# Moving halves of two products and one split in the last rounds of a two-layer graph kernel

## The chip, the cores and the metric

The kernel runs on one core of a Trainium2 chip. The metric is the device time of one execution in microseconds (us). Lower is better. The profile is that of one execution by the hardware profiler; times in it count from the start of its span.

## The reference

32 graphs of 256 nodes with 256 features go through two layers with layer norms and residuals. The change lies in the last graphs' second layer:

```
h = relu(layernorm(x))                       # in the kernel h2
H = adj != 0 ; w = first row of adj
A(v) = D^-1 H B^-1 H^T v                     # twice: 256 -> 512 (W1) and 512 -> 256 (W2)
g = relu(A(h @ W1.T) + b1)
q = layernorm(g) * gamma + beta, times W2.T
y = A(q) + b2 + h + x                        # what is stored
```

## The kernel before

Every product is made of three fp32r products of halves: each operand is split into a high half (a copy rounded to fp32r) and a low half (the operand less its high half). So between two products of TensorE there is a copy, usually on ScalarE (names ending in `_hi`), and a subtraction on VectorE or GpSimd (names ending in `_lo`, most by the helper `low_half`, L701).

The engines' programs are written by hand, one per engine. Each has a fill, a loop over the graphs in which the stages of neighbouring graphs are interleaved, and a `drain` for the last graphs. Each engine works strictly in the order of its program and waits on counting semaphores. The last three graphs are called `z0`, `z1` and `z2`; `z2` is the very last. Each graph has two chunks of 128 nodes, c = 0 and 1.

The stages of a graph that matter here, in the order in which one feeds the next:

- `h_2` and `h2_high` (ScalarE, L554 and L561) and `h2_low` (VectorE in the drain, L854) make h2 and its halves. `h_2` needs the scale and bias that GpSimd's `norm2` makes (the last operation is that of L363).
- `uT` (TensorE, L1105) multiplies h2 by the halves of the graph's matrix A. The halves of A come from `A_high` (ScalarE, L519) and `A_low` (VectorE, L721). `uT_high` (ScalarE) and `uT_low` (VectorE) split uT.
- `hidden` (TensorE, L1137) multiplies uT by W1, chunk by chunk; `conv1` (VectorE, L716) scales and adds the bias; `relu_g` (ScalarE, L539) makes g. All operations of `product` are recorded at L1071.
- `g_transposed` (TensorE, L1163) transposes one chunk of g into `ps_gT[c]`, banks 0 and 1, by four transposes (L1168); `gT_high` (ScalarE, L523) and `gT_low` (VectorE, L848) split it.
- `q_raw` (TensorE, L1194) multiplies one chunk of gT by W2, 12 matmuls. `final_q` (VectorE, L711; `final_q_last`, L1003, for z2) normalises it; `q_high` (ScalarE, L531) and `q_low` (GpSimd, L351, for z1; VectorE, L1009, for z2) split it.
- `y_half(g, k)` (TensorE, L1171) adds the part of chunk k of q to both chunks of y: six matmuls (L1177), PSUM banks 5 and 2 for z0, 5 and 3 for z1, 4 and 2 for z2. `final_y` (VectorE, L857; `final_y_last`, L1012, for z2) makes what is stored.
- For z2 the variance of g comes from VectorE's `stats_3` and `aggr_3` (L996, L1000), and GpSimd's `rstd_last` (L461) takes the root.

SyncE stores z0 and z1 whole (256 KB each, L257, when `final_y` is done) and z2 in two halves of 128 KB (L299), one behind the other in its own order, and waits for the last to land before the program ends.

`q_hi` and `q_lo` exist once, so what reads z1's halves has to be ahead of what writes z2's.

Of the kernel before, what the change touches and what calls it, by code (L numbers as in the profile page):

```python
# [6 lines left out]
ACT = mybir.ActivationFunctionType  # L7
# [3 lines left out]
P = 128  # L11
# [37 lines left out]
def gnn_two_layers_kernel(nc, x, xT, adjT, WabT, W1T, b1, gamma, beta, W2T, b2, out):  # L49
# [25 lines left out]
    with ExitStack() as ctx:  # L75
        def sb(name, shape, dt=F32):
            return ctx.enter_context(nc.sbuf_tensor(name, shape, dt))
# [60 lines left out]
        gT_hi, gT_lo = sb("gT_hi", [P, NC, HC, P], F32R), sb("gT_lo", [P, NC, HC, P], F32R)  # L138
        q = sb("q", [P, NC, F])
        q_hi, q_lo = sb("q_hi", [P, NC, F], F32R), sb("q_lo", [P, NC, F], F32R)  # L140
        y = [sb(f"y{i}", [P, NC, F]) for i in range(2)]


# [29 lines left out]
        def ps_y(g):  # L173

            if not isinstance(g.round, int) or g.off < B - 3:
# [10 lines left out]
        adj_loaded = [sem(f"adj_loaded{i}") for i in range(2)]  # L186
        y_stored = [sem(f"y_stored{i}") for i in range(2)]
        names = ("const_zeroed const_ready "
                 "wab_hi_ready wab_ready w1_hi_ready w1_ready w2_scaled w2_sums_ready w2_centred cb_summed cb_ready w2_mean_ready w2g_ready stats3_ready mv3_ready ve_last_ready rstd_last_ready y_last_ready y_last_done w2_hi_ready w2_ready "
                 "mean1_ready QV_ready R_ready A_ready uT_ready w1out_ready gT_ready q_ready y_ready "  # L190
                 "adj_hi_ready QV_copied uT_hi_ready B_hi_ready g_ready hT_hi_ready gT_hi_ready A_hi_ready "
                 "h2_ready q_hi_ready "
# [4 lines left out]
                 "norm2_ready x1b_ready h2_lo_ready q_lo_ready ypart_ready").split()  # L197
        s = {n: sem(n) for n in names}
        (const_zeroed, const_ready,
         wab_hi_ready, wab_ready, w1_hi_ready, w1_ready, w2_scaled, w2_sums_ready, w2_centred, cb_summed, cb_ready, w2_mean_ready, w2g_ready, stats3_ready, mv3_ready, ve_last_ready, rstd_last_ready, y_last_ready, y_last_done, w2_hi_ready, w2_ready,  # L200
         mean1_ready, QV_ready, R_ready, A_ready, uT_ready, w1out_ready, gT_ready, q_ready, y_ready,
         adj_hi_ready, QV_copied, uT_hi_ready, B_hi_ready, g_ready, hT_hi_ready, gT_hi_ready, A_hi_ready,
         h2_ready, q_hi_ready,
# [277 lines left out]
        def _(act):  # L481
# [41 lines left out]
            def gT_high(g, c):  # L523
                act.wait_ge(gT_ready, g.count(NC, c + 1))
                act.activation(gT_hi[:, c, :, :], ps_gT[c], ACT.Copy).then_inc(gT_hi_ready, 1)  # L525
# [4 lines left out]

            def q_high(g, c):  # L531
                act.wait_ge(qf_ready, g.count(NC, c + 1))
                act.activation(q_hi[:, c, :], q[:, c, :], ACT.Copy).then_inc(q_hi_ready, 1)  # L533

            def hT_high(g):
                act.wait_ge(zT_ready, g.count(1))
# [2 lines left out]
            def relu_g(g_, c):  # L539
                act.wait_ge(conv1_ready, g_.count(NC, c + 1))  # L540
                act.activation(g[:, c, :], g[:, c, :], ACT.Relu, accum_out=gsum[:, c:c + 1]).then_inc(g_ready, 1)  # L541
# [12 lines left out]
            def h_2(g):  # L554
                act.wait_ge(norm2_ready, g.count(1))
                for c in range(NC):
                    i = act.activation(h2[:, c, :], x1[:, c, :], ACT.Relu, scale=rstd2[:, c:c + 1],  # L557
                                       bias=nmr2[:, c:c + 1])
                i.then_inc(h2_ready, 1)
# [107 lines left out]
            def drain():  # L667
                uT_high(z1)
                B_low(z2)
                q_high(z0, 0)  # L670
                q_high(z0, 1)
                relu_g(z1, 0)
                A_high(z2, 0)
                relu_g(z1, 1)
                A_high(z2, 1)
                gT_high(z1, 0)
                h_2(z2)
                h2_high(z2)
                gT_high(z1, 1)
                mean_3(z1)  # L680
                squares_3(z1)
                uT_high(z2)
                q_high(z1, 0)
                q_high(z1, 1)
                relu_g(z2, 0)
                relu_g(z2, 1)
                gT_high(z2, 0)
                gT_high(z2, 1)
                q_high(z2, 0)
                q_high(z2, 1)  # L690
# [4 lines left out]
        def _(dve):  # L695
# [5 lines left out]
            def low_half(ready, count, out_, whole, hi, lo_ready):  # L701
                dve.wait_ge(ready, count)
                dve.tensor_tensor(out_, whole, hi.bitcast(F32), ALU.subtract).then_inc(lo_ready, 1)  # L703
# [12 lines left out]
            def conv1(g_, c):  # L716
                dve.wait_ge(w1out_ready, g_.count(NC, c + 1))
                dve.scalar_tensor_tensor(out=g[:, c, :], in0=ps_w1(g_)[c][:, :], scalar=Dn[g_.slot4][:, c:c + 1],  # L718
                                         in1=b1_bc[:, :], op0=ALU.mult, op1=ALU.add).then_inc(conv1_ready, 1)
# [122 lines left out]
            def B_low(g):  # L842
                dve.wait_ge(Be_lo_ready, g.count(1))
                for c in range(NC):
                    dve.tensor_scalar(B_lo[:, c, 0:N], HT[:, c, :].bitcast(F32), Be_lo[:, c:c + 1], None,
                                      ALU.mult).then_inc(B_lo_ready, 1)

            def gT_low(g, c):  # L848
                low_half(gT_hi_ready, g.count(NC, c + 1), gT_lo[:, c, :, :], ps_gT[c], gT_hi[:, c, :, :], gT_lo_ready)
# [146 lines left out]
            def stats_3(c):  # L996
                dve.wait_ge(g_ready, z2.count(NC, c + 1))
                dve.bn_stats(stats3[:, c, :], g[:, c, :]).then_inc(stats3_ready, 1)

            def aggr_3(c):  # L1000
                dve.bn_aggr(mv3[:, c, :], stats3[:, c, :]).then_inc(mv3_ready, 1)
# [5 lines left out]
                                         in1=cb_bc[:, :], op0=ALU.mult, op1=ALU.add).then_inc(qf_ready, 1)  # L1007

            def q_low(c):  # L1009
                low_half(q_hi_ready, z2.count(NC, c + 1), q_lo[:, c, :], q[:, c, :], q_hi[:, c, :], q_lo_ready)  # L1010

            def final_y_last(c):  # L1012
                dve.wait_ge(y_last_ready, c + 1)
# [4 lines left out]
            def drain():  # L1018
                uT_low(z1)
                degrees(z2)  # L1020
                dve.wait_ge(rstd3_ready, z0.count(1))
                final_q(z0, 0)
                deg_rec(z2)
                final_q(z0, 1)
                aggregate(z2)
                dve.wait_ge(Dn_ready, z1.count(1))
                conv1(z1, 0)
                residual(z2)
                stats_2(z2)
                dve.wait_ge(stats2_ready, z2.count(1))  # L1030
                aggr_2(z2)
                conv1(z1, 1)
                A_low(z2, 0)
                A_low(z2, 1)
                D_rec(z2)
                gT_low(z1, 0)
                D_n(z2)
                h2_low(z2)
                gT_low(z1, 1)
                final_y(z0)  # L1040
                uT_low(z2)
                dve.wait_ge(rstd3_ready, z1.count(1))
                final_q(z1, 0)
                final_q(z1, 1)
                dve.wait_ge(Dn_ready, z2.count(1))
                conv1(z2, 0)
                conv1(z2, 1)
                stats_3(0)
                dve.wait_ge(stats3_ready, 1)
                gT_low(z2, 0)  # L1050
                aggr_3(0)
                stats_3(1)
                dve.wait_ge(stats3_ready, 2)
                gT_low(z2, 1)
                aggr_3(1)
                final_y(z1)
                final_q_last(0)
                q_low(0)
                final_q_last(1)
                q_low(1)  # L1060
                final_y_last(0)
                final_y_last(1)

# [3 lines left out]
        def _(pe):  # L1067
# [11 lines left out]
            def part(c):  # L1079
                return slice(c * P, (c + 1) * P)  # L1080
# [89 lines left out]

            def y_half(g, k):  # L1171
                pe.wait_ge(q_lo_ready, g.count(NC, k + 1))
                for c in range(NC):
                    pairs = [(A_hi[g.slot4][:, k, part(c)], q_hi[:, k, :]), (A_hi[g.slot4][:, k, part(c)], q_lo[:, k, :]),
                             (A_lo[g.slot4][:, k, part(c)], q_hi[:, k, :])]
                    for n, (lhsT, rhs) in enumerate(pairs):
                        i = pe.matmul(ps_y(g)[c], lhsT, rhs, start=k == 0 and n == 0, stop=k == 1 and n == 2)  # L1177
                    if k == 1 and g.last:
                        i.then_inc(y_last_ready, 1)
                if k == 1 and not g.last:  # L1180
                    i.then_inc(y_ready, 1)
# [67 lines left out]
            def drain():  # L1249
                uT(z1)  # L1250
                R(z2)
                A(z2, 0)
                hidden(z1)
                A(z2, 1)
                pe.wait_ge(conv1_ready, z1.count(NC, 1))
                pe.wait_ge(x1_ready, z2.count(1))
                y_half(z0, 0)
                g_transposed(z1, 0)
                g_transposed(z1, 1)
                y_half(z0, 1)  # L1260
                q_raw(z1, 0)
                uT(z2)
                q_raw(z1, 1)
                hidden(z2)
                y_half(z1, 0)
                g_transposed(z2, 0)
                y_half(z1, 1)
                g_transposed(z2, 1)
                q_raw(z2, 0)
                q_raw(z2, 1)  # L1270
                y_half(z2, 0)
                y_half(z2, 1)

# [31 lines left out]
```

## Time and profile before

| | |
|---|---|
| median of 3 runs | 492.81 us (492.75 to 492.89) |
| the profiled execution's own time | 492.43 us |
| its span, first to last instruction | 490.3 us |
| busy in the span | PE 479.9, PEld 442.8, DVE 424.6, ACT 382.4, POOL 322.1 us |
| granted TensorE clock | 1.000 |

The span is what the records cover; 2.13 us of the profiled execution's time lie outside of it. PE is TensorE's matmul queue, PEld its weight loads, DVE VectorE, ACT ScalarE, POOL GpSimd, SP SyncE. An instruction's line can be that of a helper. The rows give start and duration of an operation; engines overlap the end of one operation with the start of the next, so the next starts a little before the end that a row shows.

### The profile page before, as it was taken

The page shows a single profiled execution, that of the slowest core. Times are in us where ns is not written, and L with a number is a line of the kernel's source. Part 1 is how long each engine was busy: PE and PEld are TensorE (multiplying, and loading weights), DVE is VectorE, ACT ScalarE, POOL GpSimd, SP SyncE. Part 2 cuts the span into 40 slices and gives each one's busy share as a digit, 9 for nine tenths or more (in the row PEclk, how much of TensorE's full clock was granted, in tenths as well). Part 3 has the DMA queues.
Part 4 walks back from the last instruction along what each step waited for, and adds up shares of the span by engine and source line. Part 5 has one row for each costly group of instructions (what it writes and reads, how often), then busy time and mean ns, then how long its engine had stood idle before and what let it go on. Part 6 is the DMA issues. An engine that isn't in the chain of part 4 may idle for free.

```text
span 490.3 us, 10961 instructions
## 1 busy us (share of the span) xinstructions
PE 479.9 (98%) x3256; PEld 442.8 (90%) x3256; DVE 424.6 (87%) x1327; ACT 382.4 (78%) x992; POOL 322.1 (66%) x505
## 2 busy tenths in 40 slices
PE   7899999999999999999999999999999999999986
PEld 7788989999999999999999999999999999999975
DVE  5888888998888898888898888899888889888875
ACT  3867887877888877888877788787788787788762
POOL 3686766667766667766666876666776666776533
PEclk9999999999999999999999999999999999999999
DMA  8534543344543344553334554334454334540001
GB/s 274 156 34 76 97 93 83 48 92 75 96 93 91 63 63 75 96 95 91 71 54 79 92 96 92 76 50 91 76 96 93 91 58 70 78 75 23 23 23 43
DMA packets 48725, 39.75 MB, mean 81 GB/s; under 512 B 10816, under 2 KB 48064, under 8 KB 48704
## 3 DMA queue, kind: packets, MB, share of 16 engines
q1 hardware_dynamic: 48704, 39.50, 42.4%
q8 instruction: 10, 0.16, 0.1%
q14 instruction: 11, 0.09, 0.1%
HBM read 27.27 MB, written 8.39 MB: 73 GB/s over the span
## 4 chain that ended last, share of the span: by engine, by line
PE 90%; DVE 4%; ACT 2%; issue 1%; DMA 1%; POOL 1%; SPq 0%; DVEq 0%; POOLq 0%; ACTq 0%
PE bank L1071 79%; PE bank L1168 5%; PE bank L1134 3%; PE bank L1128 3%; DMA WabT_raw<-WabT 1%; DVE g L718 1%; DVE x L803 0%; ACT g L541 0%; DVE stats L810 0%; ACT h L557 0%; DVE hT_lo L738 0%; DVE Wab_lo L698 0%; POOL rstd L361 0%; DVE gT_lo L703 0%; POOL h_lo L372 0%
## 5 line engine op out<-in xcount | busy, mean ns | idle before, releaser
L372 POOL TENSOR_TENSOR h_lo<-h,h_hi 128x512 fp32r<-128x512 f32 x29 | 37.6, 1296 | 71.0 <-ACT h_hi L563 71.0
L1071 PE MATMUL bank<-W_hi,gT_hi 128*128 128x256 f32 x256 | 72.4, 283 | 1.0 <-DVE gT_lo L703 1.0
L1071 PE MATMUL bank<-W_lo,gT_hi 128*128 128x256 f32 x256 | 72.4, 283 | 0.0
L1071 PE MATMUL bank<-W_hi,gT_lo 128*128 128x256 f32 x256 | 72.4, 283 | 0.0
L541 ACT ACTIVATE g<-g 128x512 f32<-128x512 f32 x64 | 40.5, 632 | 22.5 <-DVE g L718 22.0
L525 ACT ACTIVATE gT_hi<-bank 128x512 fp32r<-128x512 f32 x64 | 38.4, 601 | 24.0 <-PE bank L1168 24.0
L1071 PE MATMUL bank<-Wab_hi,hT_hi 128*128 128x512 f32 x128 | 53.3, 416 | 0.5 <-DVE Wab_lo L698 0.5
L703 DVE TENSOR_TENSOR uT_lo<-bank,uT_hi 128x512 fp32r<-128x512 f32 x32 | 22.1, 692 | 36.0 <-ACT uT_hi L529 36.0
L718 DVE SCALAR_TENSOR_TENSOR g<-bank,Dn,b_bc 128x512 f32<-128x512 f32 x64 | 48.0, 750 | 6.0 <-PE bank L1071 3.7
L1071 PEld LDWEIGHTS bank<-W_hi,gT_hi 128*128 128x128 f32 x256 | 49.0, 191 | 2.8 <-issue 1.4
L557 ACT ACTIVATE h<-x,nmr,rstd 128x256 f32<-128x256 f32 x64 | 35.0, 594 | 21.1 <-POOL nmr L363 21.1
L1071 PE MATMUL bank<-Wab_lo,hT_hi 128*128 128x512 f32 x128 | 50.5, 395 | 0.0
L1071 PE MATMUL bank<-W_hi,uT_hi 128*128 128x512 f32 x128 | 50.4, 394 | 0.0
L1071 PE MATMUL bank<-Wab_hi,hT_lo 128*128 128x512 f32 x128 | 50.4, 394 | 0.0
L1071 PE MATMUL bank<-W_hi,uT_lo 128*128 128x512 f32 x128 | 50.3, 393 | 0.0
L1071 PEld LDWEIGHTS bank<-W_lo,gT_hi 128*128 128x128 f32 x256 | 49.0, 191 | 1.3
L1071 PE MATMUL bank<-W_lo,uT_hi 128*128 128x512 f32 x128 | 49.8, 389 | 0.0
L1071 PEld LDWEIGHTS bank<-W_hi,gT_lo 128*128 128x128 f32 x256 | 49.0, 191 | 0.0
L533 ACT ACTIVATE q_hi<-q 128x256 fp32r<-128x256 f32 x64 | 26.8, 418 | 25.0 <-DVE q L713 20.6
L353 POOL TENSOR_TENSOR q_lo<-q,q_hi 128x256 fp32r<-128x256 f32 x62 | 44.8, 744 | 1.6 <-ACT q_hi L533 1.6
L568 ACT ACTIVATE squares<-g,nmean 128x512 f32<-128x512 f32 x62 | 44.3, 724 | 0.0
L703 DVE TENSOR_TENSOR gT_lo<-bank,gT_hi 128x512 fp32r<-128x512 f32 x64 | 43.6, 681 | 0.8 <-ACT gT_hi L525 0.7
(132 smaller groups left out, 1756.0 us busy)
## 6 DMA issues: line engine op xcount, KB each, us to landing
x_s<-x SPq DMA_DIRECT2D x32, 256.0 KB, 2.9
xT_s<-xT SPq DMA_DIRECT2D x32, 256.0 KB, 3.1
adjT_s<-adjT SPq DMA_DIRECT2D x32, 256.0 KB, 2.7
out<-y SPq DMA_DIRECT2D x31, 256.0 KB, 2.2
mean_bc<-mean_row SPq DMA_DIRECT2D x29, 128.0 KB, 6.3
WabT_raw<-WabT SPq DMA_DIRECT2D x2, 256.0 KB, 5.2
W2T_raw<-W2T SPq DMA_DIRECT2D x1, 512.0 KB, 5.7
W1T_raw<-W1T SPq DMA_DIRECT2D x1, 512.0 KB, 6.9
```

Of the source, the lines that this page charges most:

```text
L353: pool.tensor_tensor(q_lo[:, c, :], q[:, c, :], q_hi[:, c, :].bitcast(F32), ALU.subtract).then_inc(q_lo_ready, 1)
L372: pool.tensor_tensor(h2_lo[:, :, :], h2[:, :, :], h2_hi[:, :, :].bitcast(F32), ALU.subtract).then_inc(h2_lo_ready, 1)
L525: act.activation(gT_hi[:, c, :, :], ps_gT[c], ACT.Copy).then_inc(gT_hi_ready, 1)
L533: act.activation(q_hi[:, c, :], q[:, c, :], ACT.Copy).then_inc(q_hi_ready, 1)
L541: act.activation(g[:, c, :], g[:, c, :], ACT.Relu, accum_out=gsum[:, c:c + 1]).then_inc(g_ready, 1)
L557: i = act.activation(h2[:, c, :], x1[:, c, :], ACT.Relu, scale=rstd2[:, c:c + 1], bias=nmr2[:, c:c + 1])
L568: i = act.activation(squares[:, c, :], g[:, c, :], ACT.Square, scale=HID ** -0.5, bias=nmean3[:, c:c + 1], accum_out=var3[:, c:c + 1])
L703: dve.tensor_tensor(out_, whole, hi.bitcast(F32), ALU.subtract).then_inc(lo_ready, 1)
L718: dve.scalar_tensor_tensor(out=g[:, c, :], in0=ps_w1(g_)[c][:, :], scalar=Dn[g_.slot4][:, c:c + 1], in1=b1_bc[:, :], op0=ALU.mult, op1=ALU ...
L1071: i = pe.matmul(out_[:, 0:rhs.shape[-1]], lhsT, rhs, start=n == 0, stop=n == len(pairs) - 1)
L1128: pe.matmul(ps_A[c][:, 0:N + 2], HT[:, e, part(c)], B_hi[:, e, :], start=e == 0, stop=False)
L1168: i = pe.transpose(ps_gT[c][:, o, :], g[:, c, part(o)], ident[:, :])
```

## The change

Four things are edited, all in the drains (and the names that they need):

- z1, TensorE: `y_half(z0, 1)` stands between the two `g_transposed(z1, ...)`, and no longer behind both. ScalarE: `A_high(z2, 1)` and `gT_high(z1, 0)` stand ahead of `relu_g(z1, 1)`.
- z2, TensorE: `g_transposed(z2, 0)` stands ahead of `y_half(z1, 0)`, and `y_half(z1, 1)` stands behind both `q_raw(z2, ...)`.
- z2's first chunk of gT gets its high half on VectorE (`gT_halves_last`), no longer on ScalarE; `stats_3` and `aggr_3` move behind it, and `final_y(z1)` moves from ahead of `final_q_last(0)` to behind the last `q_low`.
- z2's q has halves of its own, `q_last_hi` and `q_last_lo`.

```
 # ScalarE, drain
                 relu_g(z1, 0)
                 A_high(z2, 0)
-                relu_g(z1, 1)
                 A_high(z2, 1)
                 gT_high(z1, 0)
+                relu_g(z1, 1)
                 h_2(z2)
                 h2_high(z2)
                 gT_high(z1, 1)
...
                 relu_g(z2, 0)
                 relu_g(z2, 1)
-                gT_high(z2, 0)
                 gT_high(z2, 1)
 # VectorE
+            def gT_halves_last():
+                dve.wait_ge(gT_ready, z2.count(NC, 1))
+                dve.tensor_copy(gT_hi[:, 0, :, :], ps_gT[0]).then_inc(gT_last_hi_ready, 1)
+                low_half(gT_last_hi_ready, 1, gT_lo[:, 0, :, :], ps_gT[0], gT_hi[:, 0, :, :], gT_lo_ready)
...
                 conv1(z2, 1)
+                gT_halves_last()
                 stats_3(0)
                 dve.wait_ge(stats3_ready, 1)
-                gT_low(z2, 0)
                 aggr_3(0)
+                low_half(gT_hi_ready, z2.count(NC, 1), gT_lo[:, 1, :, :], ps_gT[1], gT_hi[:, 1, :, :], gT_lo_ready)
                 stats_3(1)
                 dve.wait_ge(stats3_ready, 2)
-                gT_low(z2, 1)
                 aggr_3(1)
-                final_y(z1)
                 final_q_last(0)
                 q_low(0)
                 final_q_last(1)
                 q_low(1)
+                final_y(z1)
                 final_y_last(0)
                 final_y_last(1)
 # TensorE, drain
                 y_half(z0, 0)
                 g_transposed(z1, 0)
+                y_half(z0, 1)
                 g_transposed(z1, 1)
-                y_half(z0, 1)
                 q_raw(z1, 0)
                 uT(z2)
                 q_raw(z1, 1)
                 hidden(z2)
+                g_transposed(z2, 0)
                 y_half(z1, 0)
-                g_transposed(z2, 0)
-                y_half(z1, 1)
                 g_transposed(z2, 1)
                 q_raw(z2, 0)
                 q_raw(z2, 1)
+                y_half(z1, 1)
                 y_half(z2, 0)
                 y_half(z2, 1)
```

`q_high`, VectorE's `q_low` and `y_half` take `q_last_hi` and `q_last_lo` for z2. The first wait on z2's `gT_hi_ready` is now for chunk 1, since ScalarE splits only that.

## Rows read from the trace of the kernel before

**Rows 1.** The page's chain that ended last, shares of the span by engine.

```profile
PE 90%; DVE 4%; ACT 2%; issue 1%; DMA 1%; POOL 1%; SPq 0%; DVEq 0%; POOLq 0%; ACTq 0%
```

**Rows 2.** Busy time by stretch: us, each engine's busy, clock, DMA share, GB/s.

```profile
400.00:414.50 14.50, 14.50 (x101) 13.45 (x101) 12.94 (x42) 11.79 (x32) 9.88 (x15) 1.00 0.48 83
...
479.20:485.20 6.00, 4.99 (x42) 4.58 (x40) 4.73 (x12) 2.23 (x5) 2.85 (x6) 1.00 0.08 27
```

**Rows 3.** Timeline of PE, z1's and z2's last stages: start, us, instruction [idle before <-releaser].

```profile
467.84 0.60 PE L1168 MATMUL bank<-ident,g 128*128 128x128 f32 x4
469.47 0.66 PE L1168 MATMUL bank<-ident,g 128*128 128x128 f32 x4 [1.03 <-ACT g L541]
...
471.14 0.35 PE L1071 MATMUL bank<-W_hi,gT_hi 128*128 128x256 f32 x1 [0.31 <-DVE gT_lo L703]
...
472.64 0.34 PE L1071 MATMUL bank<-A_hi,h_hi 128*128 128x256 f32 x1
...
479.28 0.60 PE L1168 MATMUL bank<-ident,g 128*128 128x128 f32 x4
...
481.70 0.36 PE L1071 MATMUL bank<-W_hi,gT_hi 128*128 128x256 f32 x1 [0.67 <-DVE gT_lo L703]
...
486.46 0.38 PE L1177 MATMUL bank<-q_hi,A_hi 128*128 128x256 f32 x1 [0.33 <-DVE q_lo L703]
```

**Rows 4.** Timeline of ACT, z1's relu to h2, then z2's two relus and gT.

```profile
468.69 0.63 ACT L541 ACTIVATE g<-g 128x512 f32<-128x512 f32 x1 [1.37 <-DVE g L718]
...
469.58 0.59 ACT L525 ACTIVATE gT_hi<-bank 128x512 fp32r<-128x512 f32 x1
470.06 1.08 ACT L557 ACTIVATE h<-x,nmr,rstd 128x256 f32<-128x256 f32 x2
...
478.25 0.63 ACT L541 ACTIVATE g<-g 128x512 f32<-128x512 f32 x1 [1.38 <-DVE g L718]
...
479.55 0.63 ACT L541 ACTIVATE g<-g 128x512 f32<-128x512 f32 x1 [0.58 <-DVE g L718]
...
480.18 0.58 ACT L525 ACTIVATE gT_hi<-bank 128x512 fp32r<-128x512 f32 x1
```

**Rows 5.** Timeline of POOL, the last operation of `norm2` for z2.

```profile
469.31 0.20 POOL L363 TENSOR_TENSOR nmr<-nm,rstd 128x2 f32<-128x2 f32 x1
```

**Rows 6.** Timeline of DVE, z2's second A and z1's gT, then h2.

```profile
469.72 0.16 DVE L723 TENSOR_SCALAR D<-bank 128x1 f32<-128x1 f32 x1 [0.66 <-ACT A_hi L521]
...
470.33 0.67 DVE L703 TENSOR_TENSOR gT_lo<-bank,gT_hi 128x512 fp32r<-128x512 f32 x1
...
471.84 0.69 DVE L703 TENSOR_TENSOR h_lo<-h,h_hi 128x512 fp32r<-128x512 f32 x1 [0.78 <-ACT h_hi L563]
```

**Rows 7.** Timeline of DVE, z2's gT to the last y.

```profile
480.87 0.69 DVE L703 TENSOR_TENSOR gT_lo<-bank,gT_hi 128x512 fp32r<-128x512 f32 x1 [0.75 <-ACT gT_hi L525]
...
481.56 0.66 DVE L998 BATCH_NORM_STATS2 stats<-g 128x6 f32<-128x512 f32 x1
482.26 0.69 DVE L703 TENSOR_TENSOR gT_lo<-bank,gT_hi 128x512 fp32r<-128x512 f32 x1
...
482.95 0.84 DVE L861 SCALAR_TENSOR_TENSOR y<-bank,Dn,y 128x256 f32<-128x256 f32 x2
483.71 0.48 DVE L1006 SCALAR_TENSOR_TENSOR q<-bank,rstd_last,cb_bc 128x256 f32<-128x256 f32 x1
...
485.98 0.43 DVE L703 TENSOR_TENSOR q_lo<-q,q_hi 128x256 fp32r<-128x256 f32 x1 [0.48 <-ACT q_hi L533]
487.12 0.88 DVE L1015 SCALAR_TENSOR_TENSOR y<-bank,Dn,y 128x256 f32<-128x256 f32 x2 [0.71 <-PE bank L1177]
```

**Rows 8.** Operations on y between 470 and 491 (durations in ns, first and last start).

```profile
L257 SPq DMA_DIRECT2D out<-y x2: 372/372/373, 474.0 to 483.8; - x2
```

**Rows 9.** SyncE's timeline at the end.

```profile
487.63 0.82 SPq L299 DMA_DIRECT2D out<-y  x2
```

**Rows 10.** DMA rate from 483 to 491 us in 40 slices of 0.2 us.

```profile
GB/s 0 0 0 0 0 0 0 0 92 358 348 338 174 0 0 0 0 0 0 0 0 0 0 0 0 0 0 164 343 185 333 272 15 0 0 0 0 0 0 0
```

More of the change, by code:

```diff
@@ L140, in gnn_two_layers_kernel @@
         q_hi, q_lo = sb("q_hi", [P, NC, F], F32R), sb("q_lo", [P, NC, F], F32R)
+        q_last_hi, q_last_lo = sb("q_last_hi", [P, NC, F], F32R), sb("q_last_lo", [P, NC, F], F32R)
         y = [sb(f"y{i}", [P, NC, F]) for i in range(2)]
@@ L188, in gnn_two_layers_kernel @@
         names = ("const_zeroed const_ready "
-                 "wab_hi_ready wab_ready w1_hi_ready w1_ready w2_scaled w2_sums_ready w2_centred cb_summed cb_ready w2_mean_ready w2g_ready stats3_ready mv3_ready ve_last_ready rstd_last_ready y_last_ready y_last_done w2_hi_ready w2_ready "
+                 "wab_hi_ready wab_ready w1_hi_ready w1_ready w2_scaled w2_sums_ready w2_centred cb_summed cb_ready w2_mean_ready w2g_ready stats3_ready mv3_ready ve_last_ready rstd_last_ready gT_last_hi_ready y_last_ready y_last_done w2_hi_ready w2_ready "
                  "mean1_ready QV_ready R_ready A_ready uT_ready w1out_ready gT_ready q_ready y_ready "
@@ L199, in gnn_two_layers_kernel @@
         (const_zeroed, const_ready,
-         wab_hi_ready, wab_ready, w1_hi_ready, w1_ready, w2_scaled, w2_sums_ready, w2_centred, cb_summed, cb_ready, w2_mean_ready, w2g_ready, stats3_ready, mv3_ready, ve_last_ready, rstd_last_ready, y_last_ready, y_last_done, w2_hi_ready, w2_ready,
+         wab_hi_ready, wab_ready, w1_hi_ready, w1_ready, w2_scaled, w2_sums_ready, w2_centred, cb_summed, cb_ready, w2_mean_ready, w2g_ready, stats3_ready, mv3_ready, ve_last_ready, rstd_last_ready, gT_last_hi_ready, y_last_ready, y_last_done, w2_hi_ready, w2_ready,
          mean1_ready, QV_ready, R_ready, A_ready, uT_ready, w1out_ready, gT_ready, q_ready, y_ready,
@@ L532, in q_high @@
                 act.wait_ge(qf_ready, g.count(NC, c + 1))
-                act.activation(q_hi[:, c, :], q[:, c, :], ACT.Copy).then_inc(q_hi_ready, 1)
+                act.activation((q_last_hi if g.last else q_hi)[:, c, :], q[:, c, :], ACT.Copy).then_inc(q_hi_ready, 1)
             def hT_high(g):
@@ L673, in drain @@
                 A_high(z2, 0)
-                relu_g(z1, 1)
                 A_high(z2, 1)
                 gT_high(z1, 0)
+                relu_g(z1, 1)
                 h_2(z2)
@@ L686, in drain @@
                 relu_g(z2, 1)
-                gT_high(z2, 0)
                 gT_high(z2, 1)
@@ L846, in B_low, with gT_halves_last @@
                                       ALU.mult).then_inc(B_lo_ready, 1)
+            def gT_halves_last():
+                dve.wait_ge(gT_ready, z2.count(NC, 1))
+                dve.tensor_copy(gT_hi[:, 0, :, :], ps_gT[0]).then_inc(gT_last_hi_ready, 1)
+                low_half(gT_last_hi_ready, 1, gT_lo[:, 0, :, :], ps_gT[0], gT_hi[:, 0, :, :], gT_lo_ready)
             def gT_low(g, c):
@@ L1009, in q_low @@
             def q_low(c):
-                low_half(q_hi_ready, z2.count(NC, c + 1), q_lo[:, c, :], q[:, c, :], q_hi[:, c, :], q_lo_ready)
+                low_half(q_hi_ready, z2.count(NC, c + 1), q_last_lo[:, c, :], q[:, c, :], q_last_hi[:, c, :], q_lo_ready)
             def final_y_last(c):
@@ L1047, in drain @@
                 conv1(z2, 1)
+                gT_halves_last()
                 stats_3(0)
                 dve.wait_ge(stats3_ready, 1)
-                gT_low(z2, 0)
                 aggr_3(0)
+                low_half(gT_hi_ready, z2.count(NC, 1), gT_lo[:, 1, :, :], ps_gT[1], gT_hi[:, 1, :, :], gT_lo_ready)
                 stats_3(1)
                 dve.wait_ge(stats3_ready, 2)
-                gT_low(z2, 1)
                 aggr_3(1)
-                final_y(z1)
                 final_q_last(0)
@@ L1060, in drain @@
                 q_low(1)
+                final_y(z1)
                 final_y_last(0)
@@ L1172, in y_half @@
                 pe.wait_ge(q_lo_ready, g.count(NC, k + 1))
+                hi, lo = (q_last_hi, q_last_lo) if g.last else (q_hi, q_lo)
                 for c in range(NC):
-                    pairs = [(A_hi[g.slot4][:, k, part(c)], q_hi[:, k, :]), (A_hi[g.slot4][:, k, part(c)], q_lo[:, k, :]),
-                             (A_lo[g.slot4][:, k, part(c)], q_hi[:, k, :])]
+                    pairs = [(A_hi[g.slot4][:, k, part(c)], hi[:, k, :]), (A_hi[g.slot4][:, k, part(c)], lo[:, k, :]),
+                             (A_lo[g.slot4][:, k, part(c)], hi[:, k, :])]
                     for n, (lhsT, rhs) in enumerate(pairs):
@@ L1258, in drain @@
                 g_transposed(z1, 0)
+                y_half(z0, 1)
                 g_transposed(z1, 1)
-                y_half(z0, 1)
                 q_raw(z1, 0)
@@ L1264, in drain @@
                 hidden(z2)
+                g_transposed(z2, 0)
                 y_half(z1, 0)
-                g_transposed(z2, 0)
-                y_half(z1, 1)
                 g_transposed(z2, 1)
@@ L1270, in drain @@
                 q_raw(z2, 1)
+                y_half(z1, 1)
                 y_half(z2, 0)
```

## The prediction

> **What bounds the kernel now.** I read the page's chain first: 90% of the chain that ended last is TensorE [rows 1]. The stretches say where it isn't. In the loop TensorE is busy for all of 14.50 us out of 14.50; in 479.20 to 485.20 it is busy for 4.99 of 6.00 [rows 2]. Only idle time of TensorE near the end, and what follows its last matmul, can be won by reordering, and the change touches nothing else. So I went through the last 25 us in the timelines. TensorE waits 1.03 us for g ahead of z1's second transposes (469.47), 0.31 us for gT_lo ahead of `q_raw(z1, 0)` (471.14) and 0.67 us for gT_lo ahead of `q_raw(z2, 0)` (481.70) [rows 3]. From there the end hangs on VectorE: two splits, two statistics and z1's final y stand in line before the first `final_q_last` at 483.71 [rows 7].
>
> Of this kernel a measurement can tell about 0.2%, 0.99 us, from no change. All sums are made against the profiled execution (492.43 us, span 490.3). The median of the runs, 492.81, is 0.38 higher; I take the difference that I find off the median.
>
> **Part 1, z1's round.** Putting `y_half(z0, 1)` between the transposes fills the 1.03 us gap with its six matmuls, but that alone wins nothing: `uT(z2)` is the next thing that must be on time, and it needs h2_lo. That ended at 471.84 + 0.69 = 472.53, and uT began 0.11 later, at 472.64 [rows 3, 6], just when the 12 matmuls of `q_raw` were through (1.50 us after 471.14). So both have to come earlier.
> - ScalarE. z1's first transposes end at 467.84 + 0.60 = 468.44 [rows 3]; `gT_high(z1, 0)` can follow at 468.47 (A's second copy, ahead of it, no longer has a relu in front). The relu follows at the pace of gT_hi to h, 470.06 - 469.58 = 0.48 [rows 4], so at 468.95. That is 0.26 later than now (468.69). `h_2` follows a relu by 480.18 - 479.55 = 0.63 [rows 4], at 469.58, where it stood at 470.06. Its operands from GpSimd are there at 469.31 + 0.20 = 469.51 [rows 5], so no more than 0.55 can be had. h2, h2_hi, h2_lo: 0.48 earlier, h2_lo ends at 472.05.
> - VectorE. The wait of 0.66 us for A_hi goes, so gT_lo moves from 470.33 to 469.67 and ends at 470.34 [rows 6]. `q_raw(z1, 0)` starts 0.14 later (as 471.14 after 471.00), at 470.48, and is through at 471.98.
> - TensorE. z1's second transposes start 0.78 after their relu starts (469.47 - 468.69), at 469.73, later than now, and are issued within 0.41; still ahead of 470.48. uT starts at 472.05 + 0.13 = 472.18, and waits 0.2 us for h2_lo. **Gain 0.46.** What is late next is h2_lo, a new wait in the place of the old ones.
>
> Up to z2's `conv1` everything then follows in line and keeps this 0.46. The squares of z1 on ScalarE and GpSimd's q_low stand beside TensorE's products, where they stood.
>
> **Part 2, z2's g, TensorE and VectorE.** The relus of z2 start at 478.25 and 479.55 [rows 4], now at 477.79 and 479.09; their transposes can start 0.78 later, at 478.57 and 479.87. The first ones stood at 479.28 behind `y_half(z1, 0)` [rows 3], at 478.82 with the 0.46 taken off: 0.25 are won, for an idle TensorE of about 0.45 us ahead of them. `y_half(z1, 0)` fills the time until 479.8, and so costs nothing. The first transposes end at 478.57 + 0.66 = 479.23 (the duration after an idle wait [rows 3]).
>
> ScalarE would be in its second relu until 479.72; VectorE's copy starts at 479.26. No row has a copy of 128x512 from PSUM on VectorE. Below it lies q_lo, half as many elements in 0.43; above it gT_lo, the same tile from the same bank with one operand more, 0.69 [rows 7]. I take 0.67, since it is nearest to the latter; statistics of as many elements take 0.66 [rows 7]. The copy ends at 479.93, the semaphore of its own engine passes in 0.04 (482.22 to 482.26), and gT_lo runs from 479.97 to 480.66. `q_raw(z2, 0)` starts 0.14 behind it, at 480.80, where it stood at 481.70: **0.90 in all.** The Trainium skill, VectorE: DVE Perf Modes, section Mode 2×_2P, says that two elements per cycle need both operands in SBUF, as PSUM has one read port for VectorE. By it the copy stays near 0.67 and the end of 0.43 falls away; no run here shows it yet.
>
> VectorE then goes on at its paces: split to statistics 0.60, statistics 0.66, own semaphore 0.04, aggregate to the next 0.09 (481.47 to 481.56). Statistics at 480.57, aggregate at 481.27, second gT_lo at 481.36, statistics at 481.96, aggregate at 482.66, `final_q_last(0)` at 482.75 instead of 483.71 [rows 7]: **0.96.** ScalarE's second gT_hi, at 479.87 + 0.66 + 0.03 + 0.58 = 481.14, is ready 0.2 ahead of its reader. The 12 matmuls of `q_raw(z2, 0)` have been issued by 482.30, so q isn't late. `final_y(z1)` gave its 0.76 (482.95 to 483.71) back; the statistics behind the first split ate part of that.
>
> From there the chain q, q_hi, q_lo, q, q_hi, q_lo, y is as before, 2.75 us to 486.46 [rows 3, 7], and ends at 485.50. TensorE meanwhile: `q_raw(z2, 1)` until 483.8, `y_half(z1, 1)` until 484.5, `y_half(z2, 0)` until 485.25. Both fit, with 0.25 to spare; own halves of q cost no instruction, only the choice of another buffer.
>
> **Part 3, what is moved onto the end.** `final_y(z1)` starts where VectorE is through with q_low, at 485.98 - 0.96 + 0.35 = 485.37, and gives way at 486.13. The last y's first half is due at 487.12 - 0.96 = 486.16 [rows 7]. Hidden, by 0.03. Its store is now issued at about 486.26 and takes SyncE 0.37 [rows 8], until 486.63; z2's first store is due at 487.63 - 0.96 = 486.67 [rows 9]. Hidden, by 0.04. The data is not. Before, z1's 256 KB ran from 484.75 to 485.5, long before z2's two halves from 488.4 to 489.4 [rows 10]. Now its bytes come 0.9 after the issue, at 487.16, and 512 KB at the rate of rows 10 (about 350 GB/s) need 1.5 us: until 488.69. z2's data alone would end at 489.4 - 0.96 = 488.44. So **0.25 is given back**; the bounds are 0 (no queue) and z1's whole 0.78. The Trainium skill, DMA: Bandwidth & Descriptors, section Queues, rings and completion order, says that the semaphore write at a DMA's end lands only after every earlier write of that DMA engine. By it z2's last store can't be seen to land before z1's data; with no such order the sum would be 491.85.
>
> Sum: 0.96 - 0.25 = 0.71. The profiled execution comes to 491.7 (span 489.6), the median to 492.81 - 0.71 = **492.1 us**.
>
> **Rivals.**
> - More is won. A copy of 0.43 lets gT_lo end at 480.42; then ScalarE's gT_hi (481.14) holds up the second split at 481.17, and `final_q_last(0)` comes at 482.56: 1.15. Without the store's 0.25 that is 491.66, with it 491.9. For it: nothing excludes a store that fits in better. Against it: gT_lo's own 0.69. Together with the scatter of a measurement, 0.22 for over 0.99 us.
> - Part 1 wins nothing: the relu, 0.26 later, or h2's split sits behind something in ScalarE's or VectorE's line that I have not seen, and uT starts at 472.64 as now. That leaves 0.50 - 0.25 = 0.25: 492.55. Against it: VectorE waits 0.78 idle for h2_hi today [rows 6]. 0.12.
> - The end is slower. z1's store comes wholly ahead of z2's halves: its issue, 0.37, and its data, 0.78, are 1.15, more than the 0.96 won: 492.81 + 0.19 = 493.0. It decides once store and final y delay the last landing by over 0.96. For it: margins of 0.03 and 0.04 us. Against it: 0.9 us lie between issue and data, so most of z1's data runs while z2's y is still being made. 0.06.
>
> **How the numbers follow.** The forecast (0.45 to 0.99 us won) has 0.60, the rivals 0.22, 0.12 and 0.06. The first rival alone is faster by over 0.2%: 0.22. The forecast, the second rival and most of the third lie within 0.2%: 0.74. What is left is slower by over 0.2%: 0.04. The range goes from 491.6, the first rival's end, to 492.6, the second's; beyond it lie about 0.15.
>
> **What would show it.** Right: uT(z2) about 0.45 earlier, behind a short wait for h2_lo; a copy of about 0.67 on VectorE and `q_raw(z2, 0)` 0.9 earlier; `final_q_last(0)` and the last y 0.95 earlier, with no statistics missing in between; the DMA rate one lump of 512 KB at the end, and a span shorter by less than the last y's shift. Wrong: a last y that waits for `final_y(z1)`; a TensorE that still waits for g ahead of `q_raw(z1, 0)`; a last landing that keeps its old distance from the last y, or is a whole store later.

## The result and the profile after

| | before | changed |
|---|---|---|
| median | 492.91 us (21 runs) | 492.03 us (21 runs) |
| ratio, 95% interval | | 0.9983 (0.9976 to 0.9989) |
| profiled execution, span | 492.43, 490.3 us | 492.06, 490.1 us |

The changed kernel is 0.88 us faster by the medians, 0.54 to 1.18 us by the interval. The forecast was 0.71, and 492.1 us for the median.

The two spans differ by only 0.24 us (the views print them to 0.1 us; the traces hold them to the nanosecond, 490.323 and 490.081, and those are used from here on), and that has to be explained before they can be compared. Both kernels run the same instructions until z1's first `conv1`, and yet that starts at different times in each profiled execution. In VectorE's timeline, first before, then changed:

```profile
465.54 0.75 DVE L718 SCALAR_TENSOR_TENSOR g<-bank,Dn,b_bc 128x512 f32<-128x512 f32 x1
```

```profile
465.97 0.75 DVE L718 SCALAR_TENSOR_TENSOR g<-bank,Dn,b_bc 128x512 f32<-128x512 f32 x1
```

It is 0.43 us later in the changed kernel's profile; over the profiles of all kernels here it lies between 464.87 and 466.06. So I count from this event. The **tail**, from it to the end of the span, was 490.323 - 465.54 = 24.78 us and is 490.081 - 465.97 = 24.11: 0.67 won. Where one kernel was profiled two or three times here, its tails agree within 0.04. To hold a time of the changed profile against one of before, take 0.43 off; such a time is called one in the times of before.

First z1's round, the changed kernel's timeline of TensorE, ScalarE and VectorE (start, us, instruction, idle before it and what ended it):

```profile
468.27 0.60 PE L1173 MATMUL bank<-ident,g 128*128 128x128 f32 x4
470.17 0.66 PE L1173 MATMUL bank<-ident,g 128*128 128x128 f32 x4 [0.58 <-ACT g L542]
...
470.82 0.35 PE L1076 MATMUL bank<-W_hi,gT_hi 128*128 128x256 f32 x1
...
472.54 0.38 PE L1076 MATMUL bank<-A_hi,h_hi 128*128 128x256 f32 x1
```

```profile
468.91 0.60 ACT L526 ACTIVATE gT_hi<-bank 128x512 fp32r<-128x512 f32 x1 [0.76 <-PE bank L1173]
469.40 0.62 ACT L542 ACTIVATE g<-g 128x512 f32<-128x512 f32 x1
...
470.01 1.08 ACT L558 ACTIVATE h<-x,nmr,rstd 128x256 f32<-128x256 f32 x2
```

```profile
470.00 0.67 DVE L703 TENSOR_TENSOR gT_lo<-bank,gT_hi 128x512 fp32r<-128x512 f32 x1
...
471.79 0.69 DVE L703 TENSOR_TENSOR h_lo<-h,h_hi 128x512 fp32r<-128x512 f32 x1 [1.06 <-ACT h_hi L564]
```

The relu (469.40) now stands behind gT_hi and is 0.28 later than it was, h2 starts 0.48 earlier (470.01 - 0.43 against 470.06 [rows 4]), and the start of `uT` (472.54 - 0.43 = 472.11 against 472.64 [rows 3]) waits for h2_lo, which ends at 472.48. The first matmul of `uT` so comes 0.53 earlier, its last 0.47 (473.95 - 0.43 against 473.99).

Then z2, TensorE and VectorE:

```profile
478.96 0.66 PE L1173 MATMUL bank<-ident,g 128*128 128x128 f32 x4 [0.30 <-ACT g L542]
...
480.27 0.65 PE L1173 MATMUL bank<-ident,g 128*128 128x128 f32 x4
481.22 0.36 PE L1076 MATMUL bank<-W_hi,gT_hi 128*128 128x256 f32 x1 [0.30 <-DVE gT_lo L703]
...
485.94 0.39 PE L1183 MATMUL bank<-q_last_hi,A_hi 128*128 128x256 f32 x1 [0.17 <-DVE q_last_lo L703]
```

```profile
479.66 0.69 DVE L850 CAST gT_hi<-bank 128x512 fp32r<-128x512 f32 x1 [0.20 <-PE bank L1173]
480.38 0.69 DVE L703 TENSOR_TENSOR gT_lo<-bank,gT_hi 128x512 fp32r<-128x512 f32 x1
480.99 0.69 DVE L1003 BATCH_NORM_STATS2 stats<-g 128x6 f32<-128x512 f32 x1
481.71 0.18 DVE L1006 BATCH_NORM_AGGREGATE mv<-stats 128x2 f32<-128x6 f32 x1
481.81 0.66 DVE L703 TENSOR_TENSOR gT_lo<-bank,gT_hi 128x512 fp32r<-128x512 f32 x1
482.38 0.69 DVE L1003 BATCH_NORM_STATS2 stats<-g 128x6 f32<-128x512 f32 x1
...
483.20 0.47 DVE L1011 SCALAR_TENSOR_TENSOR q<-bank,rstd_last,cb_bc 128x256 f32<-128x256 f32 x1
...
484.49 0.48 DVE L1011 SCALAR_TENSOR_TENSOR q<-bank,rstd_last,cb_bc 128x256 f32<-128x256 f32 x1
...
485.80 0.87 DVE L866 SCALAR_TENSOR_TENSOR y<-bank,Dn,y 128x256 f32<-128x256 f32 x2
486.60 0.88 DVE L1020 SCALAR_TENSOR_TENSOR y<-bank,Dn,y 128x256 f32<-128x256 f32 x2
```

The copy is there as a CAST of 0.69. The line from it to `final_q_last` (483.20) has no hole but the passing of semaphores. The last y starts at 486.60, which is 20.63 us behind z1's first `conv1`, where it was 487.12 - 465.54 = 21.58 [rows 7]: 0.95 won. TensorE's idle time is where it was to be taken from; the stretch 479.20 to 485.20 in the view by stretch (PE, PEld, DVE, ACT, POOL, clock, DMA share, GB/s) had 4.99 us of TensorE [rows 2] and has

```profile
479.20:485.20 6.00, 5.70 (x47) 5.35 (x46) 4.98 (x11) 1.94 (x5) 2.79 (x5) 1.00 0.00 0
```

(the stretch is not quite the same piece of work, since the changed profile runs 0.43 later). At the very end SyncE's timeline and the DMA rate from 483 to 491 us in slices of 0.2 us:

```profile
486.70 0.37 SPq L258 DMA_DIRECT2D out<-y  x1
487.11 0.96 SPq L300 DMA_DIRECT2D out<-y  x2
```

```profile
GB/s 0 0 0 0 0 0 0 0 0 0 0 0 0 0 0 0 0 0 0 0 0 0 20 297 343 358 338 348 338 333 241 5 0 0 0 0 0 0 0 0
```

One lump of 512 KB at about 340 GB/s stands where two lumps of 256 KB stood almost 3 us apart [rows 10]. From the start of the last y to the end of the span it was 490.323 - 487.12 = 3.20 us and is 490.081 - 486.60 = 3.48. So 0.28 of the 0.95 are given back, and 0.67 is left. The last packet of data ends at 489.49 us in the trace of before and at 489.25 in that of the changed kernel; the end of the span comes 0.83 us behind it in both.

### The profile page after: what moved, and what is told of

It reads as the page before. It is cut to its first block, busy times and chain, and to the rows that moved or that the text cites. A ratio compares the mean times of both kernels' runs of the same rounds, so it can differ in the third digit from the quotient of the medians.

```text
span 490.1 us, 10959 instructions
## 1 busy us (share of the span) xinstructions
PE 481.1 (98%) x3256; PEld 443.4 (90%) x3256; DVE 425.0 (87%) x1328; ACT 382.3 (78%) x991; POOL 321.9 (66%) x505
## 4 chain that ended last, share of the span: by engine, by line
PE 91%; DVE 3%; ACT 2%; issue 1%; POOL 1%; DVEq 0%; POOLq 0%; ACTq 0%
PE bank L1076 79%; PE bank L1173 5%; PE bank L1139 3%; PE bank L1133 3%; PE bank L1099 1%; DVE g L718 1%; ACT h L558 1%; ACT g L542 0%; ACT h_hi L564 0%; DVE hT_lo L738 0%; DVE x L803 0%; DVE h_lo L703 0%; POOL rstd L362 0%; POOL h_lo L373 0%; DVE gT_lo L703 0%
## 5 line engine op out<-in xcount | busy, mean ns | idle before, releaser
L368 POOL TENSOR_TENSOR adj_lo<-adjT_s,adj_hi 128x512 fp32r<-128x512 f32 x32 | 41.5, 1296 | 2.9 <-ACT adj_hi L548 2.9
```

What stands on the lines that cost most here:

```text
L368: pool.tensor_tensor(adj_lo[:, :, :], adjT_s[g.slot][:, :, :], adj_hi[:, :, :].bitcast(F32), ALU.subtract).then_inc(adj_lo_ready, 1)
```

## The experiments

**Each half of the change by itself, and the store.** In the first, the kernel before gets z1's part alone:

```
 # ScalarE
-                relu_g(z1, 1)
                 A_high(z2, 1)
                 gT_high(z1, 0)
+                relu_g(z1, 1)
 # TensorE
                 g_transposed(z1, 0)
+                y_half(z0, 1)
                 g_transposed(z1, 1)
-                y_half(z0, 1)
```

> Only z1's part of the change (TensorE's and ScalarE's order). The tail is measured from the start of z1's first conv1 to the end of the span: before 490.3 - 465.54 = 24.8 us, changed kernel 490.1 - 465.97 = 24.1 us. My theory (h2's split decides when uT of z2 starts): uT 0.46 us earlier and all of it passed on, tail 24.3, ratio to before 0.9991, and no overlap of stores. Rival (z1's part wins nothing by itself, the wait only moves): tail 24.8, ratio 1.000.

Measured: ratio 0.9993 (0.9984 to 1.0002), by the medians 0.31 us faster. z1's first `conv1` starts at 465.44 and the last y at 486.56: 21.12, that is 0.46 won; the tail is 489.748 - 465.44 = 24.31. My theory's numbers; the rival falls.

The second is the changed kernel with just that part taken back.

```
 # ScalarE
+                relu_g(z1, 1)
                 A_high(z2, 1)
                 gT_high(z1, 0)
-                relu_g(z1, 1)
 # TensorE
                 g_transposed(z1, 0)
-                y_half(z0, 1)
                 g_transposed(z1, 1)
+                y_half(z0, 1)
```

> Only z2's part, z1's order as before. My theory: last y_half 0.50 us nearer to z1's first conv1 (0.96 less the 0.46 of z1's part), 0.25 us given back to the store of z1, tail 24.5, ratio 0.9995. Rival (z2's part holds nearly all of it): last y 0.9 us nearer, tail 24.1, ratio 0.9985.

Measured: ratio 0.9995 (0.9986 to 1.0004), 0.17 us by the medians. From 465.41 the last y is 21.11 away (486.52), 0.47 won, and the tail is 490.009 - 465.41 = 24.60: 0.29 of the 0.47 are given back. The rival (0.9) falls. 0.46 and 0.47 make 0.93 of the 0.95 measured together, so the halves add up. By time alone neither can be told from no change; by the tails, one profile each, they can.

The third takes z1's store out.

```
-                store_y(z1)
...
-                for g in (z0, z1):
+                for g in (z0,):
```

> The changed kernel without the store of z1 (graph 30 of the output is not written). My theory (z1's 256 KB stand ahead of z2's halves on the DMA engines): all engines as in the changed kernel, last landing 0.25 us earlier, tail 23.9, ratio to before 0.998. Rival 1 (no queue, the landing is bound by its own latency): tail 24.1. Rival 2 (all of z1's data, 0.78 us, is paid): tail 23.35.

Measured: ratio 0.9977 (0.9968 to 0.9986). The last y is at 486.56, 20.65 behind 465.91, as in the changed kernel; the end of the span comes 489.739 - 486.56 = 3.18 us later, as in the kernel before (3.20) and not as in the changed one (3.48). The tail is 23.83, so z1's store costs 0.28 by the tails and 0.30 from the last y on. Both rivals (0 and 0.78) fall. SyncE's timeline and the DMA rate of this kernel:

```profile
487.07 0.82 SPq L299 DMA_DIRECT2D out<-y  x2
```

```profile
GB/s 0 0 0 0 0 0 0 0 0 0 0 0 0 0 0 0 0 0 0 0 0 0 0 0 102 348 205 292 323 41 0 0 0 0 0 0 0 0 0 0
```

The two issues take 0.82, not 0.96, and the bytes are back in two humps of their own.

**z1's y brought forward.** If the store costs because it is late, it should be had back by making z1's y earlier. TensorE has room ahead of z2's two transposes and behind them, VectorE while it waits for ScalarE's q_hi:

```
 # TensorE (y_half takes the chunks of y that it makes)
                 hidden(z2)
+                y_half(z1, 0, (0,))
                 g_transposed(z2, 0)
-                y_half(z1, 0)
+                y_half(z1, 0, (1,))
+                y_half(z1, 1, (0,))
                 g_transposed(z2, 1)
+                y_half(z1, 1, (1,))
                 q_raw(z2, 0)
                 q_raw(z2, 1)
-                y_half(z1, 1)
 # VectorE
                 final_q_last(0)
+                final_y_z1(0)
                 q_low(0)
                 final_q_last(1)
+                final_y_z1(1)
                 q_low(1)
-                final_y(z1)
```

`final_y_z1(c)` is one of the two operations of `final_y`, the first with its waits, the second with its signal.

> The changed kernel with z1's y brought forward: three of its matmuls ahead of z2's first transposes, six between them, three behind the second ones, and its two final operations on VectorE in the waits for q_last's high halves. My theory: TensorE's idle time there (0.30 us before each, by the profile) takes them nearly free, z1's store is issued 1.3 us earlier and its data is through before z2's halves begin: tail 23.9, ratio to before 0.998. Rival 1 (TensorE or VectorE has less room than that, transposes or q come later by 0.2 us): tail 24.1. Rival 2 (the store's data wasn't what cost): last y as in the changed kernel and tail 24.1.

Measured: ratio 0.9979 (0.9970 to 0.9988), 0.96 us by the medians. The last y is 20.61 behind z1's first `conv1` (486.67 - 466.06), as in the changed kernel; the tail is 489.869 - 466.06 = 23.81, 0.30 shorter than that kernel's. Both rivals fall. The timeline of VectorE shows the two operations of y in their places; q's first low half starts 0.96 us behind its q, where it was 0.95 in the changed kernel:

```profile
483.27 0.47 DVE L1011 SCALAR_TENSOR_TENSOR q<-bank,rstd_last,cb_bc 128x256 f32<-128x256 f32 x1
483.66 0.48 DVE L1021 SCALAR_TENSOR_TENSOR y<-bank,Dn,y 128x256 f32<-128x256 f32 x1
484.23 0.42 DVE L703 TENSOR_TENSOR q_last_lo<-q,q_last_hi 128x256 fp32r<-128x256 f32 x1
484.57 0.48 DVE L1011 SCALAR_TENSOR_TENSOR q<-bank,rstd_last,cb_bc 128x256 f32<-128x256 f32 x1
484.96 0.47 DVE L1021 SCALAR_TENSOR_TENSOR y<-bank,Dn,y 128x256 f32<-128x256 f32 x1
```

In its DMA rate z1's lump is through before z2's begins:

```profile
GB/s 0 0 0 0 0 0 0 0 0 0 0 0 0 0 0 0 36 348 348 333 246 0 0 0 0 251 323 185 353 200 0 0 0 0 0 0 0 0 0 0
```

**z1's part taken apart.** TensorE's order alone, ScalarE as before:

> The kernel before with only TensorE's order of z1's part changed (y_half of z0 between z1's transposes), ScalarE as before. My theory (the gap filled is not the one that counts, h2's split is): uT of z2 and the last y as before, last y 21.58 us behind z1's first conv1, tail 24.8. Rival (the waits of 1.03 and 0.31 us that TensorE loses are won): last y 21.1 to 21.3.

One execution: 465.38 to the last y at 486.94 is 21.56, the tail 24.76. Nothing is won. In TensorE's timeline the waits have only changed places, from 1.03 and 0.31 [rows 3] to 0.31 and 1.02:

```profile
469.30 0.66 PE L1168 MATMUL bank<-ident,g 128*128 128x128 f32 x4 [0.31 <-ACT g L541]
470.98 0.35 PE L1071 MATMUL bank<-W_hi,gT_hi 128*128 128x256 f32 x1 [1.02 <-DVE gT_lo L703]
```

ScalarE's order alone, TensorE as before:

> The kernel before with only ScalarE's order of z1's part changed, TensorE as before. My theory: h2's split ends 0.48 us earlier, but TensorE has y_half of z0 behind the later transposes and is through with q_raw only at 472.38 in the times of before, so uT and the last y come 0.26 us earlier: 21.32 behind z1's first conv1, tail 24.5. Rival 1 (ScalarE's order is all): 21.12. Rival 2 (nothing without TensorE's order): 21.58.

One execution: 465.05 to 486.32 is 21.27, 0.31 won (I had 0.26), tail 24.47. So ScalarE's order brings two thirds, and TensorE's the rest once ScalarE's is there.

**The copy back on ScalarE.**

```
 # ScalarE
                 relu_g(z2, 1)
+                gT_high(z2, 0)
                 gT_high(z2, 1)
 # VectorE
-                gT_halves_last()
                 stats_3(0)
                 dve.wait_ge(stats3_ready, 1)
                 aggr_3(0)
-                low_half(gT_hi_ready, z2.count(NC, 1), gT_lo[:, 1, :, :], ps_gT[1], gT_hi[:, 1, :, :], gT_lo_ready)
+                gT_low(z2, 0)
+                gT_low(z2, 1)
```

> The changed kernel with the high half of z2's first gT on ScalarE again, behind its second relu, and VectorE's first statistics moved ahead of the first low half. My theory: q_raw of z2 starts 0.35 us later, but the statistics that went ahead give most of it back: final_q_last 0.14 us later than in the changed kernel, last y 20.77 us behind z1's first conv1 (changed kernel 20.63). Rival 1 (the copy on VectorE is worth the whole 0.35): 20.98. Rival 2 (nothing, statistics pay for all): 20.63.

Measured: ratio 0.9990 (0.9981 to 0.9999); the last y at 486.00, 20.94 behind 465.06. That is 0.31 later than in the changed kernel: rival 1, and my theory missed. VectorE's timeline of this kernel says why:

```profile
482.45 0.48 DVE L1012 SCALAR_TENSOR_TENSOR q<-bank,rstd_last,cb_bc 128x256 f32<-128x256 f32 x1 [0.24 <-PE bank L1077]
...
483.89 0.48 DVE L1012 SCALAR_TENSOR_TENSOR q<-bank,rstd_last,cb_bc 128x256 f32<-128x256 f32 x1
```

The first q is 0.16 late (482.45 - 465.06 = 17.39, changed kernel 483.20 - 465.97 = 17.23), close to the 0.14 that I had, but not because VectorE came late: the line shows it waiting 0.24 us for the matmuls of the first `q_raw`, and without that wait it would be 0.08 earlier than in the changed kernel. The second one is 0.31 late (18.83 against 18.52). It has to wait for the 24 matmuls of both `q_raw`, which started 0.37 later (480.68 - 465.06 = 15.62 against 15.25). In TensorE's timeline the last of them, first here and then in the changed kernel, is

```profile
483.50 0.28 PE L1077 MATMUL bank<-W_hi,gT_lo 128*128 128x256 f32 x1
```

```profile
484.05 0.28 PE L1076 MATMUL bank<-W_hi,gT_lo 128*128 128x256 f32 x1
```

Here it ends at 483.78, and q starts 0.11 later, at 483.89. I had not followed this bound to the second q. In the changed kernel the matmuls end at 484.33; with the same 0.11 q could start at 484.44, and VectorE starts it at 484.49. So this bound lies only about 0.05 below VectorE's own chain.

**The best version beside the changed kernel.** The version with z1's y brought forward again:

> The version with z1's y brought forward once more, for its time beside the before kernel. By its first runs: ratio 0.998, 0.9 to 1.0 us faster than before, with the last landing no longer behind z1's data. A rival, that its advantage over the changed kernel is only scatter, would show as a ratio of 0.9985 or more.

Ratio 0.9978 (0.9968 to 0.9987), tail 488.897 - 465.05 = 23.85. Then both on one chip in one session:

> The changed kernel itself, beside the version with z1's y brought forward, on one chip. Tail 24.1 as in its first profile, 512 KB in one lump at the end; 0.6 to 0.9 us faster than before (ratio 0.998 to 0.9988). If its first result owed something to the chip, the ratio would be 0.999 or more.

> The version with z1's y brought forward, on the same chip as the changed kernel. My theory (0.25 to 0.3 us of store no longer paid): tail 23.85, median 0.2 to 0.35 us below that of the changed kernel. Rival (no difference beyond scatter, the order of the stores is free): tail 24.1, medians within 0.1 us.

| | median | ratio to before, interval | last y behind z1's conv1 | tail |
|---|---|---|---|---|
| before, that session | 491.94 us | | | |
| changed | 491.01 us | 0.9981 (0.9972 to 0.9990) | 20.62 us | 24.11 us |
| z1's y brought forward | 490.81 us | 0.9979 (0.9970 to 0.9988) | 20.63 us | 23.83 us |

The tails stand 0.28 us apart, the medians 0.20. The intervals of the times overlap, so that the last version is faster than the changed kernel is shown by the profiles, three against two, and not by the times alone.

## Where the prediction held and where it missed, point by point

- **Part 1, 0.46.** Measured by itself 0.46. The reason held too: TensorE's gap alone is worth nothing (21.56 against 21.58), ScalarE's order makes h2_lo early, and both are wanted. `q_raw` of z1 started at 470.39 in the times of before, where I had 470.48, for the second A_low came closer behind the first than I allowed; it makes no difference to the gain, since uT waits for h2_lo, which is late next, as forecast.
- **Part 2, 0.90 to q_raw and 0.96 to the first q.** In the times of before `q_raw` of z2 starts at 480.79 and q at 482.77 (forecast 480.80 and 482.75). The copy took 0.69, between my 0.43 and 0.69 at the upper end, where I took 0.67. The trace agrees with the Trainium skill's rule of one PSUM read port for VectorE (VectorE: DVE Perf Modes, section Mode 2×_2P): the copy from PSUM took as long as the subtraction of the same tile. No run has the same copy from SBUF beside it. With the copy back on ScalarE (and the first statistics ahead of the splits) 0.31 was lost, where z2's part by itself wins 0.47; what the earlier transposes and the moved final y bring, each by itself, no run shows.
- **The chain behind q, 2.75.** 483.20 to 485.94 is 2.74. But I named only 0.25 of slack for TensorE's y and none for the second q, whose matmuls are through only just in time for it; the copy on ScalarE showed that this bound was near. That it didn't bind here is luck.
- **Part 3, the engines.** The final y of z1 and its store are hidden from the engines, as forecast: the last y starts 0.66 behind its matmuls (486.60 - 485.94), as before [rows 3, 7], and z2's first store is issued 0.51 behind the last y (487.11 - 486.60), as before [rows 7, 9].
- **Part 3, the data.** The **time of the store's data is the term that was mis-sized**: forecast 0.25 given back, measured 0.28 in the changed kernel and 0.28 to 0.30 by leaving the store out. In the times of before its bytes began at 487.16, as forecast, but the 512 KB took 1.66 us, first to last packet, and not 1.5, so they were through at 488.82 instead of 488.69 (and 487.16 + 1.5 is 488.66). z2's data alone would have ended at 489.49 - 0.95 = 488.54 and not at 488.44, as before it ended a little later than I read off [rows 10]. The two errors, 0.13 and 0.10, nearly cancel; that is luck. SyncE's two last issues took 0.96 instead of 0.82, which I had not counted; nothing shows a part of theirs in the 0.28, as the lump has no hole and the end follows its last packet at the same 0.83.
- **Part 3, the order of the writes.** The end came behind the whole lump, as by the Trainium skill's rule that the semaphore write lands only after the engine's earlier writes (DMA: Bandwidth & Descriptors, section Queues, rings and completion order). But no run here tests this rule: SyncE waits for z1's store, too, before the program ends, so all 512 KB had to be through in any case. The prediction's 491.85 for a chip with no such order left that wait out.
- **The sum.** 0.95 - 0.28 = 0.67 by the tails, 0.71 forecast, 0.88 and 0.93 by the medians of two sessions. The intervals (0.54 to 1.18 us in the first) hold both. What makes up the 0.21 to 0.26 between tails and medians stays open: the part of the program ahead of z1's first `conv1` differs by up to 1.2 us from profile to profile, and I have no experiment on it. With the other kernels measured in several runs the medians show from 0.16 less (z1's part alone, 0.31 against 0.47) to 0.20 more than the tails, so it may be scatter. That 492.03 lies so close to 492.1 is luck in part: over 21 runs the median of before came out 0.10 above that of the three runs that the forecast starts from.
- **Rivals.** That z1's part wins nothing fell with the first experiment; that the end is slower fell with the tails; the fast copy, the first rival's mechanism, fell with 0.69.

## What to carry to other kernels

A gap of an engine that the chain passes through is not a gain: ask what the next instruction but one waits for, and fill the gap on that path. Work that is moved behind the last chain takes its store with it, and that store shares the DMA engines with the last one; the better place was in the short waits of the chain itself. When a wait is taken out, work out when every other input of the steps behind it is there; the next bound can lie 0.05 us below. For differences of half a microsecond, measure in the profiles from the last event that both kernels share, since spans scatter by more than the change.

## What the runs showed of the hardware

SyncE's issue of a 128 KB store took longer while an earlier store of 256 KB had just been issued. In the view of operations on y, changed kernel, then the version with z1's y brought forward (ns, minimum, median, maximum):

```profile
L300 SPq DMA_DIRECT2D out<-y x2: 447/457/467, 487.1 to 487.6; - x2
```

```profile
L300 SPq DMA_DIRECT2D out<-y x2: 344/386/428, 487.2 to 487.6; - x2
```

All four profiles in which z1's store is issued about 0.4 us ahead of the last two show 0.96 us for the pair, the eight others 0.82. What makes the difference wasn't tried.
